# Thirty-two filler matmuls among the solver steps and the second layer's first pair, ten at the start, and finer opening waits

## What was changed

Twenty matmuls of 256 columns in half precision, on constants, go behind `jac.0.0` to `jac.0.14`, `turn.0` and four merging stages of the first group. Twelve more go into the second layer around its first pair. Ten matmuls of 512 columns on a tile that VectorE fills with ones run before the gate matmuls. A projection now does all high parts first and waits for the low part of its tile only before the matmuls that read it. The first tile's low part is made by VectorE instead of GpSimd, and the waits on `xT` and `wba` are apart. Layer 2's order becomes a written list; the order of its other stages stays.

```diff
-pj.1.2.0 split.11 silu.1.0 conv.1.1.1 pj.1.2.1 jac.0.0 conv.1.1.2 jac.0.1 conv.1.1.3 jac.0.2 conv.1.2.1 jac.0.3 at.0
+pj.1.2.0 split.11 silu.1.0 conv.1.1.1 pj.1.2.1 jac.0.0 busy.0.0 conv.1.1.2 jac.0.1 busy.0.1 conv.1.1.3 jac.0.2 busy.0.2 conv.1.2.1 jac.0.3 busy.0.3 at.0
...
+LAYER_2 = """
+A.0 B.0.0 sign.0.0 rope.0.0 sign.0.1 B.0.1 rope.0.1 sign.0.2 B.0.2 rope.0.2 A.1 split_q.2 B.1.0 split_k.2 C.0
+sign.1.0 rope.1.0 sign.1.1 B.1.1 rope.1.1 sign.1.2 D.0 busy.0.0 busy.0.1 B.1.2 busy.0.2 busy.0.3 rope.1.2 scale.0 A.2 busy.0.4 busy.0.5 split_q.3 split_o.0 E.0 busy.0.6 busy.0.7 B.2.0 busy.0.8 busy.0.9 F.0 busy.0.10 busy.0.11
...
+                def stay_busy(n):
+                    for _ in range(n):
+                        pe.matmul(Z, yl[:, 0, 0, :], yl[:, 0].rearrange("p h t -> p (h t)"), start=True, stop=True)
...
                     if n == 0:
-                        pe.wait_ge(l_xT, 32)
+                        pe.wait_ge(d_busy, 1)
+                        stay_busy(10)
+                        pe.wait_ge(l_xT, 16)
+                        pe.wait_ge(l_wba, 16)
...
-                    for k in ks:
-                        for part, (w, x) in enumerate(split_parts(place[tile])):
+                    pe.wait_ge(a_wh, n + 1)
+                    for part, (w, x) in enumerate(((high, xh), (high, xl), (low, xh))):
+                        if n == 0 and part == 1:
+                            pe.wait_ge(d_xl, 1)
+                        if part == 2:
+                            low_made(pe, n)
+                        for k in ks:
...
+                def busy(n):
+                    pe.matmul(X[:, 0:2 * P], e.ident16, e.warm[:, 0:2 * P], start=True, stop=True)
...
-                act.wait_ge(l_xT, 32)
+                act.wait_ge(l_xT, 16)
...
+                dve.memset(yl[:, 0], 1.0).then_inc(d_busy, 1)
                 dve.wait_ge(a_xh, 1)
                 dve.tensor_tensor(xl, xT, xh.bitcast(F32), ALU.subtract).then_inc(d_xl, 1)
+                dve.wait_ge(a_wh, 1)
+                dve.tensor_tensor(wl[0], raw_tile(0), wh[0].bitcast(F32), ALU.subtract).then_inc(d_wl, 1)
...
-                for n in range(2):
-                    split_tile(n)
+                split_tile(1)
...
+                def busy(u, n):
+                    pe.matmul(bC[:, T:2 * T], e.ident16, e.warm[:, 0:T], start=True, stop=True)
```

More of the change, by code:

```diff
@@ L228 @@
 conv.1.0.2 krs.0 pj.1.1.0 decay.0.0 ssq.0 decay.0.1 knorm.0 kht.0 split.10 pj.1.1.1 tap.1.1 tap.1.2 conv.1.0.3 kk.0
-pj.1.2.0 split.11 silu.1.0 conv.1.1.1 pj.1.2.1 jac.0.0 conv.1.1.2 jac.0.1 conv.1.1.3 jac.0.2 conv.1.2.1 jac.0.3 at.0
[L230 to L235, removed]
+pj.1.2.0 split.11 silu.1.0 conv.1.1.1 pj.1.2.1 jac.0.0 busy.0.0 conv.1.1.2 jac.0.1 busy.0.1 conv.1.1.3 jac.0.2 busy.0.2 conv.1.2.1 jac.0.3 busy.0.3 at.0
+split.12 tap.1.3 pj.1.3.0 split.13 jac.0.4 busy.0.4 pj.1.3.1 conv.1.2.2 conv.1.2.3 jac.0.5 busy.0.5 jac.0.6 busy.0.6 conv.1.3.1 conv.1.3.2
+mask.0.1 pj.1.4.0 jac.0.7 busy.0.7 conv.1.3.3 pj.1.4.1 jac.0.8 busy.0.8 split.14 conv.1.4.1 jac.0.9 busy.0.9 conv.1.4.2 pj.1.5.0 tap.1.4
+jac.0.10 busy.0.10 split.15 conv.1.4.3 tap.1.5 pj.1.5.1 jac.0.11 busy.0.11 conv.1.5.1 tap.1.6 jac.0.12 busy.0.12 conv.1.5.2 mask.0.2 jac.0.13 busy.0.13
+conv.1.5.3 silu.1.1 pre.1 split.16 pj.1.6.0 jac.0.14 busy.0.14 pj.1.6.1 split.17 pj.1.7.0 expand.0 tap.1.7 conv.1.6.1 turn.0 busy.0.15
+pj.1.7.1 plus_one.0 conv.1.6.2 lev_y.0.0 busy.0.16 conv.1.6.3 split.18 silu.1.2 lev_t.0.0 busy.0.17 conv.1.7.1 conv.1.7.2 conv.1.7.3
+split.19 z.0.0 lev_y.0.1 busy.0.18 lev_t.0.1 busy.0.19 z.0.1 kdec.0 split.20 split.21 lev_y.0.2 z.0.2 lev_t.0.2 silu_q.1 solve0.0.0 kv.1
 squares.1 krs.1 solve1.0.0 decay.1.0 split.22 solve2.0.0 knorm.1 decay.1.1 ssq.1 state.0.0 kht.1 state.0.1 kk.1
@@ L269, with stages @@
 """
-def layer_1_order():
-    for word in LAYER_1.split():
+LAYER_2 = """
+A.0 B.0.0 sign.0.0 rope.0.0 sign.0.1 B.0.1 rope.0.1 sign.0.2 B.0.2 rope.0.2 A.1 split_q.2 B.1.0 split_k.2 C.0
+sign.1.0 rope.1.0 sign.1.1 B.1.1 rope.1.1 sign.1.2 D.0 busy.0.0 busy.0.1 B.1.2 busy.0.2 busy.0.3 rope.1.2 scale.0 A.2 busy.0.4 busy.0.5 split_q.3 split_o.0 E.0 busy.0.6 busy.0.7 B.2.0 busy.0.8 busy.0.9 F.0 busy.0.10 busy.0.11
+C.1 sign.2.0 rope.2.0 sign.2.1 B.2.1 rope.2.1 sign.2.2 D.1 B.2.2 rope.2.2 scale.1 A.3 split_q.4 G.0 split_o.1 E.1
+B.3.0 split_k.4 F.1 C.2 sign.3.0 rope.3.0 sign.3.1 B.3.1 rope.3.1 sign.3.2 D.2 B.3.2 rope.3.2 scale.2 A.4 split_q.5
+G.1 split_o.2 E.2 B.4.0 F.2 C.3 sign.4.0 rope.4.0 sign.4.1 B.4.1 rope.4.1 sign.4.2 D.3 B.4.2 rope.4.2 scale.3 A.5
+split_q.6 G.2 split_o.3 E.3 B.5.0 split_k.6 F.3 C.4 sign.5.0 rope.5.0 sign.5.1 B.5.1 rope.5.1 sign.5.2 D.4 B.5.2
+rope.5.2 scale.4 A.6 split_q.7 G.3 split_o.4 E.4 B.6.0 F.4 C.5 sign.6.0 rope.6.0 sign.6.1 B.6.1 rope.6.1 sign.6.2
+D.5 B.6.2 rope.6.2 scale.5 A.7 G.4 split_o.5 E.5 B.7.0 F.5 C.6 sign.7.0 rope.7.0 sign.7.1 B.7.1 rope.7.1 sign.7.2
+D.6 B.7.2 rope.7.2 scale.6 G.5 split_o.6 E.6 F.6 C.7 D.7 scale.7 G.6 split_o.7 E.7 F.7 G.7
+"""
+def stages(table):
+    for word in table.split():
         name, *numbers = word.split(".")
@@ L355, in layer1 @@
             S(n) for n in "d_r d_w d_tk d_tq d_o d_onT d_rope p_kr a_kr p_kv a_kv".split())
-        d_mask, a_ssk = S("d_mask"), S("a_ssk")
+        d_wl, l_wba = S("d_wl"), S("l_wba")
+        d_mask, a_ssk, d_busy = S("d_mask"), S("a_ssk"), S("d_busy")
         g_bg, g_qsq, g_db, g_mi, g_mask, g_kd, d_r16, g_r1, g_on = (
@@ L369, in layer1 @@
         PROJ = set("pj tap conv silu".split())
-        ONCE = set("split gate context context_rows context_keys first_queries".split())
-        program = list(layer_1_order())
+        ONCE = set("busy split gate context context_rows context_keys first_queries".split())
+        program = list(stages(LAYER_1))
         tiles = []
@@ L380, in layer1, with run @@
         merged = {0: (), 1: [(slice(s, s + 32), slice(s + 32, s + 64)) for s in (0, 64)], 2: [(slice(0, 64), slice(64, P))]}
-        def run(eng, stages):
+        def run(eng, fns):
             for name, g, *args in program:
-                if name in stages:
-                    stages[name](*((g, g % 2) if name not in ONCE else (g,) if name == "split" else ()), *args)
+                if name in fns:
+                    fns[name](*((g, g % 2) if name not in ONCE else (g,) if name == "split" else ()), *args)
         def raw_tile(n):
@@ L394, in tile_used, with low_made @@
             eng.wait_ge({"z": s_pz, "pj": s_pp}[kind], (8 if kind == "pj" else HG) * g + c + 1)
+        def low_made(eng, n):
+            eng.wait_ge(*((g_wl, n) if n else (d_wl, 1)))
         def tile_split(eng, n):
             eng.wait_ge(a_wh, n + 1)
-            eng.wait_ge(g_wl, n + 1)
+            low_made(eng, n)
         def wait(eng, sem, n):
@@ L411, in load_qkv @@
                         tile_split(sp, place["pj", g - 2, dst + n - 1])
+                        if g == 2 and part == 0:
+                            tile_split(sp, 0)
                     sp.dma_start(wp[g % 2][:, dst:dst + n], a["W_qkv"][g, :, dst:dst + n]).then_inc(l[g % 2], 16)
@@ L424, in _ @@
                 sp.dma_start(xT, a["xT"]).then_inc(l_xT, 16)
-                sp.dma_start(wba, a["W_ba"]).then_inc(l_xT, 16)
+                sp.dma_start(wba, a["W_ba"]).then_inc(l_wba, 16)
                 load_qkv(0, 0)
@@ L474, in gate_ @@
                         ins.then_inc(p_ba, 1)
+                        stay_busy(0)
                     if n == 3:
@@ L515, in context_keys, with project @@
                     ins.then_inc(p_kr, 1)
-                def split_parts(n):
-                    tile_split(pe, n)
+                def project(bank, tile, ks):
+                    n = place[tile]
                     high, low = (w[n % RING].rearrange("p (k m) -> p k m", k=DC) for w in (wh, wl))
-                    return (high, xh), (high, xl), (low, xh)
-                def project(bank, tile, ks):
-                    for k in ks:
-                        for part, (w, x) in enumerate(split_parts(place[tile])):
+                    pe.wait_ge(a_wh, n + 1)
[5 more added lines that the diff above has]
+                        for k in ks:
                             ins = pe.matmul(bank, w[:, k, :], x[:, k, :], start=(k == 0 and part == 0),
@@ L544, in pj @@
                             pe.wait_ge(a_xh, 1)
-                            pe.wait_ge(d_xl, 1)
                         if c < 2 and f >= 2:
@@ L771, in proj_out @@
                         ins.then_inc(p_out, 1)
-                run(pe, dict(gate=gate_, context=context, context_keys=context_keys, z=zt, pj=pj, kv=kv, ssq=ssq_,
+                def busy(n):
+                    pe.matmul(X[:, 0:2 * P], e.ident16, e.warm[:, 0:2 * P], start=True, stop=True)
+                run(pe, dict(busy=busy, gate=gate_, context=context, context_keys=context_keys, z=zt, pj=pj, kv=kv, ssq=ssq_,
                              decay=decay, kht=kht, kk=kk, jac=jac, turn=turn, lev_y=lev_y,
@@ L1294, in layer2 @@
         bF = bA
```

(13 more changed lines are left out.)

## The computation

```python
# layer 1: gated delta rule attention (16 value heads, 8 key heads of 128)
mixed = causal_conv_silu(x @ W_qkv, conv_w)          # 512 -> 4096
z = x @ W_z
beta, g = sigmoid(x @ W_b), -exp(A_log) * softplus(x @ W_a + dt_bias)
for t in steps:                                      # solved in chunks of 128 rows
    S = S * exp(g[t])
    S = S + k[t] (v[t] - k[t] S) * beta[t]
    o[t] = q[t] S
x = layernorm(x + (rmsnorm(o) * silu(z)) @ W_out)
# layer 2: cross attention in a latent space (16 heads), layer 3: ternary feed forward
q_big = rope((x @ Wq.T) @ w_kc_q)
attn = softmax((q_big @ W_qr) @ (rope(ctx) @ W_kr).T)
x = layernorm(x + ((attn @ rope(ctx)) @ w_kc_kv) @ Wo.T)
x = layernorm(x + ffn(x))
```

## The kernel as it stood

| What | Value |
|---|---|
| Median of three runs | 414.25 us |
| The profiled execution's own time | 413.53 us |
| Span of its slowest core (core 2), range of all cores | 411.8 us, 405.7 to 411.8 us |
| TensorE matmul busy, weight load busy | 371.8 us (90%), 303.3 us (74%) |
| VectorE, ScalarE, GpSimd busy | 233.1, 234.8, 248.6 us |
| Core 2: gate matmuls start; the first projection matmul starts | 5.17 us; 11.76 us |
| Core 2: first `w_high` and first `w_low` operation start | 9.64 us; 10.35 us |
| Core 2: VectorE's gate chain, released by the landing of `pack32` | 10.71 us |
| Core 2: ScalarE's table load ahead of `eG` and `kdec` starts | 17.68 us |
| 256-column matmuls, start to start, around 15 us and around 20 us | 0.21 us, 0.11 us |

### Its profile

How to read it: one execution, slowest core, us unless ns; L and a number is a source line. 1 busy time by engine, 2 the same in 40 slices (tenths; PEclk the granted TensorE clock), 3 DMA queues, 4 the chain that set the end, 5 groups by cost and what they waited for, 6 DMA issues and landing times. The chain is left out here.

```text
span 411.8 us, 7946 instructions; the slowest of 8 cores (405.7 to 411.8 us)
## 1 busy us (share of the span) xinstructions
PE 371.8 (90%) x3023; PEld 303.3 (74%) x3023; DVE 233.1 (57%) x464; ACT 234.8 (57%) x496; POOL 248.6 (60%) x216
## 2 busy tenths in 40 slices
PE   3689888999999999999999987869999999898993
PEld 3679787998869977896559546658888887556782
DVE  1654856268754678464543356628655785454544
ACT  2578416964457545774434423577867776446660
POOL 0468578748995689949902722955869853342332
PEclk9989858999999999999999999969999999999998
DMA  7999040200009200092005309998695761000001
GB/s 162 319 306 246 10 154 2 102 2 4 0 4 281 117 2 2 2 287 97 3 2 189 119 0 206 298 318 251 174 285 172 242 186 70 2 0 2 0 2 51
DMA packets 11702, 48.05 MB, mean 117 GB/s; under 512 B 1296, under 2 KB 1808, under 8 KB 9872
## 3 DMA queue, kind: packets, MB, share of 16 engines
q1 hardware_dynamic: 11664, 47.54, 38.0%
HBM read 47.01 MB, written 0.52 MB: 115 GB/s over the span
## 5 line engine op out<-in xcount | busy, mean ns | idle before, releaser
L526 PE MATMUL bank<-xh,w_high 128*128 128x256 f32 x192 | 63.5, 331 | 6.6 <-POOL w_low L1147 3.0
L1147 POOL TENSOR_TENSOR w_low<-wp,w_high 128x512 fp32r<-128x512 f32 x32 | 40.6, 1282 | 29.7 <-ACT w_high L834 29.5
L526 PE MATMUL bank<-xl,w_high 128*128 128x256 f32 x192 | 57.6, 300 | 0.0
L526 PE MATMUL bank<-xh,w_low 128*128 128x256 f32 x192 | 57.5, 299 | 0.0
L1647 POOL TENSOR_TENSOR rot<-rot 128x1024 f32<-128x1024 f32 (+1 forms) x16 | 29.5, 1848 | 34.9 <-DVE rot L1562 34.9
L526 PEld LDWEIGHTS bank<-xh,w_high 128*128 128x128 f32 x192 | 39.9, 208 | 8.0 <-issue 5.5
L526 PEld LDWEIGHTS bank<-xl,w_high 128*128 128x128 f32 x192 | 40.3, 210 | 0.1
L526 PEld LDWEIGHTS bank<-xh,w_low 128*128 128x128 f32 x192 | 40.2, 209 | 0.0
L769 PE MATMUL bank<-wo,at 128*128 128x512 f32 x64 | 33.7, 621 | 0.0
L622 PEld LDWEIGHTS bank<-tc,mneg 128*128 128x128 f16 x448 | 17.1, 99 | 12.6 <-DVE tc L1038 7.1
L1002 DVE SCALAR_TENSOR_TENSOR yv<-bank,pack,yv 128x255 f32<-128x255 f32 (+2 forms) x48 | 22.8, 478 | 5.5 <-ACT yv L843 4.7
(11 more groups left out here) (276 smaller groups left out, 1115.0 us busy)
## 6 DMA issues: line engine op xcount, KB each, us to landing
wp<-in_W_qkv SPq DMA_DIRECT2D x8, 512.0 KB, 11.5
wp<-in_W_qkv SPq DMA_DIRECT2D x4, 1024.0 KB, 12.3
wz<-in_W_z SPq DMA_DIRECT2D x4, 1024.0 KB, 9.8
wo<-in_W_out SPq DMA_DIRECT2D x4, 1024.0 KB, 10.7
wkq<-in_w_kc_q SPq DMA_DIRECT2D x4, 768.0 KB, 10.4
wkv<-in_WgT SPq DMA_DIRECT2D x6, 512.0 KB, 7.2
wp<-in_WqT SPq DMA_DIRECT2D x6, 512.0 KB, 9.4
wkv<-in_WuT SPq DMA_DIRECT2D x5, 512.0 KB, 10.8
```

The source lines that it names most:

```text
L526: ins = pe.matmul(bank, w[:, k, :], x[:, k, :], start=(k == 0 and part == 0), stop=(k == DC - 1 and part == 2))
L1147: pool.tensor_tensor(wl[n % RING], raw_tile(n), wh[n % RING].bitcast(F32), ALU.subtract).then_inc(g_wl, 1)
```

## Timing with the edit

Run time went down by 1.2%.

The changed kernel takes 408.91 us (median of four runs, 408.38 to 434.54) against 414.02 us for the kernel before in the same comparison. The ratio is 0.9883, with a 95% interval of 0.9857 to 0.9909, so it is 1.2% or about 5 us faster. Some executions of every kernel here show the cores of one die, sometimes of both, at a lower clock and take some 425 us and more; all ratios leave them out.

The account below looks back on a forecast made before the run. The prediction took TensorE, busy 90% of the span, to bound the kernel. It summed 0.4 + 1.7 + 0.8 - 1.7 = 1.2 us, thought near 3 us likelier, and forecast 411 us, between 406.5 and 415 us.

Parts of the forecast that it names:

- The clock in the solver stretch: Solver stretch, core 2 at clock 0.64: even chance that fillers keep it up, 3 us at best, 1.7 us expected.
- The clock at 18 to 26 us: Low clock of 0.5 for 3.4 us there, costing 1.7 us: even chance of winning it back, 0.8 us counted.
- The opening: First projection's late, half-rate start: 0.4 us counted of nearly 4, as the chain to the gate results hardly moves.
- The price of the fillers: 32 fillers at 0.11 us, 3.5 us together: those before a wait free, half counted as cost, 1.7 us.
- Layer 2: Second layer: its idle time of 4.37 us stays, since fillers ahead of it run out early; no gain counted.
- both low clocks going together: Solver stretch and 18 to 26 us: the likelier case is that both low stretches go, gaining near 3 us.

## Review

### Why the prediction was right in direction and range, and too small in size

The main cause of the 1.2% is in two parts of nearly equal size, both in the first layer: the 20 matmuls between the solver steps, which keep TensorE's clock up, and the finer waits, which take TensorE off GpSimd's subtractions. The 20 fillers alone, added to the kernel before, gave a ratio of 0.9945 (2.3 us); the change without them gave 0.9953 (1.9 us); together it is 0.9883. Without the ten matmuls at the start the ratio was 0.9903, without the twelve in layer 2 0.9881: neither group brings anything that can be measured.

- **The clock in the solver stretch** was forecast as an even chance, 1.7 us expected and 3 us at best. The mechanism was right, the size too small. With the fillers alone, added to the kernel before, the clock at 44 to 68 us rose to 1.00 or 0.93 on every core, from 0.64 to 1.00 before, and the solver stretch fell from 138.1 to 136.0 us on average. It took 139.9 us on the slowest core before and 135.5 us on the core that kept its clock, so the slowest core lost 4.4 us, not 3.1. The 3.1 us were the difference of two whole spans, and the faster core had other losses in it: it reached the first Jacobi step 0.7 us later and took 0.6 us more from the softmax transposes to the end. (Even chances on 3 us are 1.5 us, not the 1.7 us of the forecast.)
- **The clock at 18 to 26 us**, a low stretch of 3.4 us, was given 0.8 us, an even chance of 1.7 us. This step failed: the slowest core still has 0.79 there, and no run ties this low clock to the change. The price of a low stretch was nearly right, 1.5 us instead of 1.7: where a core escapes it (clock 1.00), it takes 22.6 or 22.7 us from the third tile to the first Jacobi step, against mostly 24.1 us at 0.79. One core escaped in the kernel before and three in the changed one, but also two when the ten opening matmuls were left out, two when the 20 fillers alone were added to the kernel before, and none when the first low part was made by GpSimd again. Which cores escape is chance as far as these runs show, and it gave the profiled execution 0.4 us on average.
- **The opening** was given 0.4 us of nearly 4, with the reason that the chain to the gate results hardly moves. It moved: from the first `w_high` operation to the third tile it is 8.39 us instead of 9.42, 1.0 us less. With each projection waiting ahead of all its parts it took 8.90 us, with the first low part back on GpSimd 8.78, without the ten opening matmuls 8.38. So 0.5 us come from the late wait, 0.4 us from the low part made on VectorE, and none from the warm start. The step that failed took the chain as bound by the landing of `pack32`, and did not see that VectorE's operations in it were held by GpSimd, nor that ScalarE waited for the second projection before the table load that leads to `kdec`. Core 2 before, then core 3 after, where that wait is gone:

```profile
17.19 0.47 ACT L843 ACTIVATE yk<-bank,pack 128x256 f32<-128x256 f32 x1 [0.87 <-PE bank L526]
17.68 1.28 ACT L810 ACT_TABLE_LOAD   x1
```

```profile
15.84 0.46 ACT L876 ACTIVATE yk<-bank,pack 128x256 f32<-128x256 f32 x1
16.32 1.28 ACT L843 ACT_TABLE_LOAD   x1
```

  The half rate of the first two tiles, 0.21 us a matmul, is as it was. The first Jacobi step came 1.7 us earlier on average; the 0.7 us beyond the 1.0 are weights that landed 0.2 us sooner and the 0.4 us of the point above, with rounding, and neither is a merit of the change.
- **The late wait inside the solver stretch** had no term at all. At full clock the stretch took 135.5 us before and 134.3 us in the changed kernel, 1.2 us less; on two cores of the change without its solver fillers it took 134.0 and 134.1 us, and 135.0 to 135.2 us when the change waited ahead of all parts. The wait on `w_low` that TensorE had there, 0.9 us on core 6 of the kernel before, is gone. So 0.8 to 0.9 us of the 1.2 us are the late wait; what brings the other 0.3 to 0.4 us was not tested.
- **The price of the fillers** was set at 1.7 us, half of 32 times 0.11 us. It is about 0.2 us in the solver stretch (134.3 us with them, 134.0 and 134.1 without, full clock each time) and nothing measurable in layer 2 (ratio 0.9881 without those twelve). In a gap of 0.39 us a filler delays nothing, and ahead of a projection it delays the first matmul by 0.02 us (0.23 us from Jacobi step to projection, 0.21 us without it). Filler and projection start at 44.58 and 44.60 us; that the filler runs while the projection's first weights load, which takes 0.19 us, would explain it, but is not shown.
- **Layer 2** was left out of the sum, and rightly for its fillers. Still the part behind the solver stretch gave back 1.0 us on average. The twelve fillers are not the reason, since without them the two parts of it, up to and from the first softmax transposes, took 87.7 and 140.0 us, against 88.0 and 140.3 us with them. The loss goes with each core's clock between 235 and 285 us: in the change without its solver fillers four cores had 1.00 there and took 84.9 to 86.0 us up to the first transposes, the four others (0.90 to 0.97) took 87.6 to 88.7. With the 20 solver fillers alone added to the kernel before, the same part took 88.3 us, against 87.3 before. Whether those fillers have a hand in it, and why some cores escape, stays open.

The steps add up to 1.2 us, which is some 413 us; the forecast of 411 us, range 406.5 to 415, leaned on both low clocks going together, and they did not. That the range held the measured 408.9 us is in part luck. The clock term and the opening were too small and the price 1.5 us too high, and the late wait inside the solver stretch was missing; against that, the 0.8 us for the clock at 18 to 26 us did not come from the change, and 1.0 us was lost behind the solver stretch.

### What to carry to other kernels

Where TensorE's granted clock falls in a stretch of small dependent matmuls, compare the same stretch, and not the whole spans, on the cores that kept their clock: the difference is what a few half precision fillers can win (4.4 us here, where whole spans said 3.1), and fillers in front of a wait are close to free (20 cost 0.2 us). When an operand comes in a high and a low part from two engines, order the matmuls by part and wait for the late part last. Warm matmuls ahead of work that another chain holds up win nothing.

### What the runs showed of the hardware that was not expected

TensorE's clock fell to 1.2 GHz in a stretch that had no long pause. On core 2 before, the gaps between 44 and 68 us were 0.39 to 0.56 us each, eight of them; after the first three, each behind a Jacobi step of 0.36 us, the granted clock was 0.50 from 48 to 64 us, and 0.64 over 44 to 68 us. The gaps alone don't decide it: core 6, with the same three gaps at the start and then one of 0.71 us, kept 1.00. With one matmul of 256 columns behind each Jacobi step, alone or with the rest of the change, all cores had 1.00 or 0.93 to 0.94. The Trainium skill, page "TensorE: Matmul & The Clock Gate", section "A second HAM failure mode: psum-queue depth-cycling", tells of a kernel in which frequent micro-idles between groups of matmuls made the clock oscillate; the trace of core 2 agrees, at gaps of 0.39 to 0.56 us, and core 6 shows that it need not happen.

Short VectorE operations are held for the length of a GpSimd operation. A multiplication of 128x32 elements by a constant takes 0.18 us alone and up to 1.19 us beside a GpSimd operation of 1.28 us, and the addition ahead of it is held too; on core 2 of the kernel before:

```profile
10.71 0.96 DVE L965 TENSOR_TENSOR g<-ba,pack 128x32 f32<-128x32 f32 x1 [1.66 <-DMA pack<-in_pack]
11.70 1.19 DVE L965 TENSOR_SCALAR g<-g 128x32 f32<-128x32 f32 x1
```

```profile
10.35 2.50 POOL L1147 TENSOR_TENSOR w_low<-wp,w_high 128x512 fp32r<-128x512 f32 x2 [9.92 <-ACT w_high L834]
```

The two VectorE operations end at 11.67 and 12.89 us, and the two subtractions, some 1.28 us each, at about 11.6 and 12.85 us. The Trainium skill, page "SBUF — State Buffer", section "SBUF: two separate sides", describes the port pair that the two engines share as an exclusive lock for a whole instruction, the loser blocking fully; the trace agrees in these four times.

The granted clock in the profile does not tell TensorE's pace in the opening. The kernel before has 1.00 at 5 to 9 us and at 10 to 18 us, but its 16 gate matmuls took 3.62 us, against 1.87 to 2.12 us behind ten warm matmuls, and on its slowest core the projection matmuls came every 0.21 us, against 0.11 us around 20 us, also at 1.00. On the slowest core of the changed kernel, where the profile gives 0.68 at 10 to 18 us, they came every 0.21 us as well.

The warm start did not outlast the pause behind it. Ten warm matmuls halved the time of the gate matmuls right behind them, but the projections that followed, on the slowest core after 3.05 us without work, ran at the same half rate as without a warm start. Nor is the warm start sure: in the other runs that kept the ten matmuls, six cores took 3.46 to 3.55 us for the gate matmuls all the same.
